# Three small jobs move from GpSimd to VectorE in a four-layer graph network kernel, with a new order of work

### Which function is being tuned?

```python
x = _layernorm(x + gcn(x, adj, weight, bias))           # norm_adj @ (x @ weight) + bias
x = _layernorm(x + attention1(x, w_qkv, w_proj, ...))   # 8 heads, scores masked by adj == 0, own layer norm inside
x = _layernorm(x + gru(x, adj, w3, u3, w4, w5, u5))     # three gated steps, all with adj @ h
x = _layernorm(x + attention3(x, Wq, Wk, Wv, Wo, ...))  # 8 heads, adj - 1 times 1e9 added to the scores
```

### What does the change do?

The remainder of a group's output (`out3`) is made by VectorE. So are the sums of `w3`, `w4`, `w5`, and the addition of the first row for the first three elements; the later elements' additions stay on GpSimd. That row is loaded after the first inputs and ahead of most weights. ScalarE scales the two query weights and halves `u5`, which VectorE did. Some nominal times are changed, and all of `RANK` was searched again, so the order of work differs everywhere.

```diff
-          "out1": 0.34}
+          "out1": 0.34, "out3": 0.34, "b0": 1.25}
...
-RANK = {"act a": -1.5, "act ax": 3, "act c": 4, "act hT": -1.5, "act hf": 0.5, "act k": 0.5, "act out0": -0.5,
...
+RANK = {"act a": -1.5, "act ax": 3, "act c": -4, "act hT": 6.5, "act hf": -5.5, "act k": 1, "act n2": 2,
...
-    for name in ("adj", "x0", "w0", "x1", "x2", "qkv1", "rest", "gru", "small", "rows"):
-        add("first", "SP", ("load", int(name[1])) if name[0] == "x" else ("raw", name))
+    for name in ("adj", "x0", "w0", "x1", "x2", "row", "qkv1", "rest", "gru", "small", "rows"):
+        add("first", "SP", ("load", int(name[1])) if name[0] == "x" else ("row", 0) if name == "row" else ("raw", name))
...
-            add("plain", "DVE", ("prep", "DVE", scaled), ("raw", loaded))
+            add("plain", "ACT", ("prep", "ACT", scaled), ("raw", loaded))
...
-        add("sums", "POOL", ("prep", "POOL", name), ("raw", "gru"))
-    add("sums_dve", "DVE", ("prep", "DVE", "u5"), ("raw", "gru"))
+        add("sums", "DVE", ("prep", "DVE", name), ("raw", "gru"))
+    add("sums_act", "ACT", ("prep", "ACT", "half_u5"), ("raw", "gru"))
...
-        add(pool, "POOL", ("pool", "scale", b), ("dve", "scale", b, NT - 1), ("row", row_at["scale", b]))
+        add(*((dve, "DVE") if b < STREAMS else (pool, "POOL")), added("scale", b), ("dve", "scale", b, NT - 1),
+            ("row", row_at["scale", b]))
...
-            add("out_pool", "POOL", ("pool", "out3", grp), ("act", "out2", grp))
+            add("out_dve", "DVE", ("dve", "out3", grp), ("act", "out2", grp))
...
+            def output_lo(grp):
...
+                wait_sig(dve, feat_hi[j], f"o{layer}{gh}", b)
+                k = dve.tensor_tensor(feat[j][:, LO, gh // HALVES, sl], o32[:, :],
+                                      feat[j][:, HI, gh // HALVES, sl].bitcast(F32), ALU.subtract)
+                out_lo[j].raised_by(k, f"o{layer}{gh}")
...
+            def first_row(b):
+                j = b % STREAMS
+                wait_sig(dve, nat_lo[j], f"x{NT - 1}", b)
+                dve.wait_ge(row_loaded, 16)
+                k = dve.tensor_tensor(res[j][:, :, :], res[j][:, :, :], wide(0, NT), ALU.add)
+                k.then_inc(first_added[j], 1)
```

More of the change, by code:

```diff
@@ L65 @@
 TO_PE = 0.2
-PREP_US = {"deg": 2.65, "mask1": 1.21, "mask3": 1.6, "warm": 3.6, "w3": 1.3, "w4": 1.3, "w4-w3": 1.3, "w5": 1.3, "dinv": 0.1, "pow": 1.05, "q1": 0.41, "q3": 0.41, "u5": 0.41,
+PREP_US = {"deg": 2.65, "mask1": 1.21, "mask3": 1.6, "warm": 3.6, "w3": 0.7, "w4": 0.7, "w4-w3": 0.7, "w5": 0.7, "dinv": 0.1, "pow": 1.05, "q1": 0.6, "q3": 0.6,
            "cols": 1.6, "bv": 0.6, "bo": 0.4, "hi_qkv1": 1.5, "lo_qkv1": 1.7,
            "lo_q3": 0.6, "hi_q3": 0.5, "bo_sum": 0.1}
-RAW_US = {"adj": (0.6, 4.9), "w0": (0.6, 6.7), "rows": (1.2, 3.0), "qkv1": (0.6, 8.4), "gru": (4.0, 9.0), "rest": (4.0, 8.7),
+RAW_US = {"adj": (0.6, 4.9), "w0": (0.6, 6.7), "rows": (1.2, 3.0), "qkv1": (0.6, 8.4), "gru": (4.0, 11.2), "rest": (4.0, 8.7),
           "small": (6.0, 3.5), "bo_sum": (0.6, 3.0)}
@@ L81, in nominal @@
     if kind == "prep":
-        return (PREP_US.get(key[2], 0.55) if key[1] == "POOL" or key[2] not in TURNED else 0.55), 0.2
+        return (PREP_US.get(key[2], 0.6) if key[2] not in TURNED or key[1] == "DVE" else 0.6), 0.2
     if kind == "load" and what < STREAMS:
@@ new lines @@
+RANK = {"act a": -1.5, "act ax": 3, "act c": -4, "act hT": 6.5, "act hf": -5.5, "act k": 1, "act n2": 2,
+        "act out0": -0.5, "act out2": -0.5, "act q": -9, "act r": -8, "act rh": 11, "act rows2": -10, "act x3T": 0.5,
+        "act z": 4, "act zt": -6.5, "dve a": 1, "dve ax": 1, "dve h": -14, "dve hT": 2.5, "dve mom_o": 2,
+        "dve norm_o": 4.5, "dve out1": 3, "dve out3": 0.5, "dve proj1": 1, "dve proj3": 6, "dve q": 6,
+        "dve res2": -2, "dve rh": -9, "dve rows2": -1, "dve scale": 3, "dve w0": -3, "dve x1T": -8.5, "dve x2T": -2,
+        "dve x3T": -2.5, "first ax 1": -100, "first ax 2": 300, "first beta": 200, "first k": 3, "first load": 300,
+        "first n0": 1, "first q": 33, "first scale 0": -10, "first scale 1": -3, "first scale 2": 0.5,
[3 rows of a table added]
+        "pool hf": 4, "pool oadd": 2, "pool out3": 0.5, "pool rstd": 5.5, "pool scale": -4, "prep adj0": 100,
+        "prep adj2": -100, "prep bo": 10, "prep deg": -30, "prep dinv": 3, "prep hi_k3": 2, "prep hi_o1": 3,
+        "prep hi_o3": -3, "prep hi_v3": 10, "prep lo_o1": 7, "prep lo_qkv1": -300, "prep lo_u5": 10,
+        "prep lo_w3": -10, "prep mask3": -300, "prep q1": -110, "prep w4": 110, "prep w4-w3": -30, "prep w5": 308,
+        "prep warm": 300, "pt": -2, "raw": 1.5, "recip": -0.5, "row": 0.5, "store": -1, "values 1": 2}
@@ L303, in adj_resnorm_kernel @@
         if scaled:
-            add("plain", "DVE", ("prep", "DVE", scaled), ("raw", loaded))
-        add("plain", "ACT", ("prep", "ACT", f"hi_{name}"), ("raw", loaded), *([("prep", "DVE", scaled)] if scaled else []))
+            add("plain", "ACT", ("prep", "ACT", scaled), ("raw", loaded))
+        add("plain", "ACT", ("prep", "ACT", f"hi_{name}"), ("raw", loaded), *([("prep", "ACT", scaled)] if scaled else []))
         add("plain", "DVE", ("prep", "DVE", f"lo_{name}"), ("prep", "ACT", f"hi_{name}"))
     for name in ("w3", "w4", "w4-w3", "w5"):
-        add("sums", "POOL", ("prep", "POOL", name), ("raw", "gru"))
-    add("sums_dve", "DVE", ("prep", "DVE", "u5"), ("raw", "gru"))
-    for name, ready in zip(turned, (("prep", "POOL", "w3"), ("prep", "POOL", "w4-w3"), ("prep", "POOL", "w5"), ("raw", "gru"),
-                                    ("prep", "DVE", "u5"))):
+        add("sums", "DVE", ("prep", "DVE", name), ("raw", "gru"))
+    add("sums_act", "ACT", ("prep", "ACT", "half_u5"), ("raw", "gru"))
+    for name, ready in zip(turned, (("prep", "DVE", "w3"), ("prep", "DVE", "w4-w3"), ("prep", "DVE", "w5"), ("raw", "gru"),
+                                    ("prep", "ACT", "half_u5"))):
         add("turned", "PE", ("prep", "PE", name), ready, opens=[("turn", name)])
@@ L320, in adj_resnorm_kernel, with added @@
     prepared += [("prep", "DVE", "mask3"), ("prep", "POOL", "cols"), ("raw", "bo_sum")]
-    for n, (what, of) in enumerate(ROWS):
-        add("rows", "SP", ("row", n), *([("pool", ROWS[n - 1][0], b) for b in ROWS[n - 1][1]] if n else [("raw", "w0")]),
+    def added(what, b):
+        return ("dve", "b0", b) if what == "scale" and b < STREAMS else ("pool", what, b)
+    for n, (what, of) in enumerate(ROWS[1:], 1):
+        add("rows", "SP", ("row", n), *[added(ROWS[n - 1][0], b) for b in ROWS[n - 1][1]],
             *([("raw", "bo_sum")] if what == "bo" else []))
@@ L345, in adj_resnorm_kernel @@
                 opens=[("w0", b, tp)])
-            add(dve, "DVE", ("dve", "w0", b, tp), ("pe", "w0", b, tp), ("pool", "scale", b),
+            add(dve, "DVE", ("dve", "w0", b, tp), ("pe", "w0", b, tp), added("scale", b),
                 frees=[("w0", b, tp)])
@@ L352, in adj_resnorm_kernel @@
             if layer == 3:
-                o_done = ("pool", "out3", block_at[1, b] * GROUPS + GROUPS - 1)
+                o_done = ("dve", "out3", block_at[1, b] * GROUPS + GROUPS - 1)
                 for tp in range(NT // 2):
@@ L440, in adj_resnorm_kernel @@
                 add(dve, "DVE", ("dve", "v", b, layer, tp), ("pe", "v", b, layer, tp), frees=[("v", b, layer, tp)])
-        o_done = [("pool", "out3", block_at[3, b] * GROUPS + GROUPS - 2 + tp) for tp in range(NT // 2)]
+        o_done = [("dve", "out3", block_at[3, b] * GROUPS + GROUPS - 2 + tp) for tp in range(NT // 2)]
         for tp in range(NT // 2):
@@ L466, in adj_resnorm_kernel @@
             add("rsum", "POOL", ("rsum", grp), ("recip", grp),
-                *([("pool", "out3", grp - 1)] if grp else []))
+                *([("dve", "out3", grp - 1)] if grp else []))
             for part in range(PARTS):
@@ L629, in adj_resnorm_kernel @@
         norm_ready = signals("norm_ready", [f"{n}{t}" for n in norms if n != "no" for t in range(NT)])
-        biased = signals("biased", ["b0", "beta", "bo"])
+        first_added = [sem(f"first_added{j}") for j in js]
+        biased = signals("biased", ["beta", "bo", "b0"])
         o_added = signals("o_added", [f"o{tp}" for tp in range(NT // 2)])
@@ L775, in _ @@
                     if n:
-                        step = {"scale": "b0"}.get(ROWS[n - 1][0], ROWS[n - 1][0])
+                        step = ROWS[n - 1][0]
                         for b in ROWS[n - 1][1]:
-                            wait_sig(sp, biased[b % STREAMS], step, b)
+                            if step != "scale":
+                                wait_sig(sp, biased[b % STREAMS], step, b)
+                            elif b < STREAMS:
+                                sp.wait_ge(first_added[b], 1)
+                            else:
+                                wait_sig(sp, biased[b % STREAMS], "b0", b - STREAMS)
                     if n == 2:
@@ L824, in _ @@
             prep_pool.raised_by(k, "ident")
```

(49 more changed lines are left out.)

### What does the profiler show before the change?

One profiled execution on the slowest core, in us unless ns is written; L12 is line 12 of the kernel. 1 busy time (PEld: TensorE's weight loads), 2 busy tenths in 40 slices (PEclk: granted clock), 3 DMA queues, 4 the chain that ended last, 5 costly groups with the idle time before them and its releaser, 6 DMA issues.

```text
span 2577.9 us, 50137 instructions
## 1 busy us (share of the span) xinstructions
PE 2528.7 (98%) x17401; PEld 2050.7 (80%) x17401; DVE 1926.8 (75%) x5483; ACT 1895.6 (74%) x4295; POOL 770.4 (30%) x1090
## 2 busy tenths in 40 slices
PE   7999999999999999999999999999999999999997
PEld 6767787888888888788888888888888888777775
DVE  7857768768587786868768587785877868676776
ACT  4867848869597785968869597685967869575677
POOL 3213141322323232242322424233232322423221
PEclk9999999999999999999999999999999999999999
DMA  4212212122121221303122131221303122021122
GB/s 142 61 25 46 50 45 53 42 54 53 45 67 30 57 48 46 77 20 78 34 56 58 29 74 37 56 51 45 77 20 67 37 55 67 21 50 27 32 48 70
DMA packets 91082, 132.14 MB, mean 51 GB/s; under 512 B 15921, under 2 KB 40146, under 8 KB 90834
## 3 DMA queue, kind: packets, MB, share of 16 engines
q1 hardware_dynamic: 90834, 128.94, 21.1%
HBM read 19.83 MB, written 8.39 MB: 11 GB/s over the span
## 4 chain that ended last, share of the span: by engine, by line
PE 92%; DVE 3%; ACT 2%; issue 1%; SPq 1%; POOL 1%; DMA 0%; ACTq 0%; POOLq 0%; DVEq 0%
PE bank L1432 18%; PE bank L1434 18%; PE bank L1433 18%; PE bank L1489 16%; PE bank L1504 9%; PE bank L1481 9%; PE bank L1509 2%; PE bank L1472 1%; PE bank L1542 1%; ACT probs L981 1%; DVE gate L1192 0%; DVE probs L1215 0%; DMA rows<-in_L_gnn_bias_dram 0%; ACT PT L990 0%; DVE vh L1281 0%
## 5 line engine op out<-in xcount | busy, mean ns | idle before, releaser
L981 ACT ACTIVATE probs<-probs,few 128x512 f32<-128x512 f32 x1024 | 734.0, 723 | 68.5 <-DVE few L1215 64.2
L1215 DVE CUSTOM_DVE_ANT_0 probs<-bank,mask 128x512 f32<-128x512 f32 x1024 | 676.1, 685 | 95.6 <-PE bank L1489 48.1
L1489 PE MATMUL bank<-ident,probs 128*128 128x128 f32 x4096 | 583.6, 273 | 14.1 <-ACT probs L981 12.4
L1489 PEld LDWEIGHTS bank<-ident,probs 128*128 128x128 f32 x4096 | 487.5, 141 | 88.0 <-issue 18.7
L1481 PE MATMUL bank<-stack 96*128 96x512 f32 x1024 | 422.2, 454 | 2.0 <-DMA stack<-qk 1.5
L990 ACT ACTIVATE PT<-bank 128x512 f32<-128x512 f32 x646 | 360.9, 595 | 65.3 <-PE bank L1509 51.5
L1226 DVE COPY PT<-bank 128x512 f32<-128x512 f32 x378 | 259.5, 687 | 67.7 <-PE bank L1509 34.8
L883 POOL TENSOR_TENSOR feat<-o,feat 128x256 fp32r<-128x256 f32 x128 | 95.2, 744 | 579.1 <-ACT feat L1003 566.9
L1432 PE MATMUL bank<-feat,W 128*128 128x512 f32 x640 | 258.7, 404 | 0.3 <-DVE feat L1182 0.2
L1434 PE MATMUL bank<-feat,W 128*128 128x512 f32 x640 | 253.1, 395 | 0.0
L1433 PE MATMUL bank<-feat,W 128*128 128x512 f32 x640 | 253.0, 395 | 0.0
(11 more groups left out here) (112 smaller groups left out, 4994.4 us busy)
## 6 DMA issues: line engine op xcount, KB each, us to landing
stack<-qk SPq DMA_DIRECT2D x768, 128.0 KB, 2.4
res<-in_x_dram SPq DMA_DIRECT2D x16, 512.0 KB, 3.9
out_dram<-res SPq DMA_DIRECT2D x16, 512.0 KB, 3.0
rows<-bo_sum SPq DMA_DIRECT2D x15, 128.0 KB, 2.9
rows<-in_L_gnn_bias_dram SPq DMA_DIRECT2D x14, 128.0 KB, 2.9
rows<-in_L_gnn_ln_beta_dram SPq DMA_DIRECT2D x14, 128.0 KB, 2.9
PT<-in_adj_dram SPq DMA_DIRECT2D x1, 1024.0 KB, 5.6
vh<-in_L_gnn_w_w_dram SPq DMA_DIRECT2D x2, 512.0 KB, 9.5
```

The costliest lines, as they stand in the source:

```text
L981: k = act.activation(p, p, ACT.Exp, bias=least[:, t % P_RING:t % P_RING + 1], scale=-1.0, accum_out=sums[:, grp % 2, q * HG + h:q * HG + h ...
L1215: k = dve.tensor_tensor_reduce(out=probs[:, t % P_RING, :], in0=place("scores", t)[:, :], in1=mask[:, half * QT + q, :], scale=1.0, scalar ...
L1489: k = pe.transpose(place("transpose", t)[:, m * P:(m + 1) * P], probs[:, t % P_RING, m * P:(m + 1) * P], ident[:, :])
```

### How long did it take before?

| what | before |
|---|---|
| median time, us | 2576.06 |
| profiled execution, us | 2579.7 |
| its span, us | 2577.9 |
| TensorE busy, us (share) | 2528.7 (98%) |
| VectorE busy, us (share) | 1926.8 (75%) |
| ScalarE busy, us (share) | 1895.6 (74%) |
| GpSimd busy, us (share) | 770.4 (30%) |
| chain that ended last | PE 92%, DVE 3%, ACT 2% |
| remainder of a group's output, GpSimd (L883) | x128, 95.2 us, mean 744 ns |

### Faster or slower?

The edit hardly moved the run time (-0.38%).

| | before | after |
|---|---|---|
| median, us (lowest to highest) | 2576.06 (2573.55 to 2578.19, 7 runs) | 2564.86 (2562.26 to 2569.86, 7 runs) |
| ratio, 95% interval | | 0.9962 [0.995, 0.9973] |
| profiled execution, us | 2579.7 | 2564.66 |

The kernel became 11.2 us faster. The profiled execution of before lay 3.6 us over its median, so the two spans differ by more: 2577.9 - 2562.9 = 15.0 us.

A forecast was written before the change was run, and what follows sets the result against it. The prediction took TensorE to bound the kernel. Its terms, 6 us for the head's wait, 1 us for clock and 3 us for filling and drain, summed to about 10 us: 2566 us, range 2555 to 2577.

The forecast's parts named there:

- The head bounds, the middle does not: Middle: TensorE busy 1197.28 of 1200 us, a couple of microseconds at most; time can be won in head, filling and drain.
- The weights are not what is late; GpSimd sits in the additions: Head: TensorE waits 8.10 us for GpSimd's first sum of weights, which comes after three first-row additions taking 7.87 us.
- The two engines hold each other up: Head: GpSimd's additions and VectorE's three subtractions seem to slow each other: 7.58 us, against 0.67 us for one alone.
- The row loaded earlier as a source of gain: Head: first row loaded earlier, a step beside moving additions and sums to VectorE; no size of its own.
- 5 to 6 us of the 8.10 us wait come back: Head: additions and sums on VectorE and the earlier row return 5 to 6 us of TensorE's 8.10 us wait.
- A shorter wait gives back 1 us of clock: Head: matmuls after the wait run at 0.74 mean clock; a shorter wait gives back perhaps 1 us more.
- The new ranks and the shorter remainder take 3 us in the filling and the drain: Of TensorE's idle 10.2 us (130 to 300 us) and 3.5 us (2540 to 2560 us), some 3 us may go.
- VectorE's extra load brings new gaps, 2582 us: Rival, in filling: score tiles wait behind VectorE's additions, sums, remainders; 12 to 15 us new gaps, 2582 us; chance slower 0.07.

The follow-up runs named there:

- the last two experiments: Kernel before with GpSimd's sums ahead of its additions, 2570.30 us; kernel before with only the three first additions moved to VectorE, 2566.66 us.

### Why was the prediction right, and where it was not?

The forecast was 2566 us, 10 us gained, in 2555 to 2577; 2564.86 us was measured. The main cause of the outcome is the three first-row additions that moved from GpSimd to VectorE. With them alone moved in the kernel before, in its old order and with the row loaded late, the kernel took 2566.66 us against 2574.71 us; with additions and sums put back on GpSimd and the row loaded late again in the kernel after, it took 2573.18 us.

That the sum of 10 us came so near is in part luck. By the profiled executions the idle time of the first 50 us fell by 4.2 us where 6 were forecast, the clock gave 6.7 us where 1 was forecast, and the filling gave 3.5 us and the drain nothing where 3 were forecast for both.

- *The head bounds, the middle does not.* Right. From 1200 to 2400 us TensorE was busy 1197.28 us before and 1196.66 us after, and the lead of the score tiles (by how much a given one starts earlier than in the kernel before), read at every 64th tile from 192 on and at 1008, stays between 10.9 and 13.9 us.
- *The weights are not what is late; GpSimd sits in the additions.* Right. With the sums ahead of the additions, the first sum started at 22.87 us instead of 31.42 us.
- *The two engines hold each other up.* Right, and stronger than the forecast had it. With only the row loaded early, the additions ran beside other work of VectorE: twelve scalings took 9.13 instead of 4.83 us, a one-input scaling 2.61 instead of 0.42 us, one of the additions took 3.32 us where the median of that kind is 2.40 us, and the kernel gained nothing (2577.24 against 2575.79 us). Remainders with one input in a PSUM bank were not slowed: in the kernel before two of them took 1.28 us with an addition beside the second, and 1.28 us with additions and sums on VectorE and nothing beside them. The Trainium skill, page SBUF — State Buffer, section Who interferes with whom, says: "A DVE instruction with two SBUF inputs contends with a GpSimd instruction that reads SBUF". The trace agrees: 128x512 subtractions with both inputs in SBUF took up to 2.82 us beside an addition of 2.4 to 2.8 us, and 0.67 us alone.
- *The row loaded earlier as a source of gain.* Wrong as a cause by itself; the forecast named it among three steps and gave it no price of its own. With only the load moved the kernel stayed at 2577.24 us, and with the load late and the jobs moved the gain was there. The new order needs the row early because VectorE makes its first addition at 13.89 us.
- *5 to 6 us of the 8.10 us wait come back.* Nearly: the wait became one of 3.31 us, and the first score tile came 5.4 us earlier. What is left of it is the end of a chain that the forecast didn't have: GpSimd waited 19.09 us for a row of biases to land, ScalarE 7.94 us for GpSimd's norm steps behind them, VectorE 4.19 us for ScalarE. For the head a better place exists: with additions and sums behind VectorE's other work in the old order, the first score tile came 7.7 us earlier, though the whole kernel was no faster (2567.84 us).
- *A shorter wait gives back 1 us of clock.* This is the term that was mis-sized, and most of what it lacked lies behind the head. In the profiled executions 6.7 of the 15.0 us are TensorE's busy time, for the same matmuls. The windows below lie on the stretches of 1.2 GHz (granted clock 0.50), of the kernel before:

```profile
28.79:39.03 10.24, 5.76 (x27) 5.79 (x28) 5.66 (x11) 1.12 (x2) 9.18 (x11) 0.50 0.09 14
124.37:127.78 3.41, 3.41 (x32) 1.60 (x34) 3.41 (x11) 0.71 (x3) 1.37 (x3) 0.50 0.47 103
138.02:141.43 3.41, 3.41 (x10) 2.67 (x9) 1.78 (x5) 2.04 (x7) 1.36 (x2) 0.50 0.22 51
257.49:260.90 3.41, 3.41 (x13) 2.72 (x12) 2.71 (x10) 3.23 (x9) 0.61 (x1) 0.50 0.61 137
414.50:417.91 3.41, 3.41 (x12) 2.73 (x11) 3.33 (x9) 3.41 (x10) 2.06 (x5) 0.50 0.34 77
2264.52:2267.94 3.42, 3.42 (x9) 2.65 (x9) 2.68 (x6) 1.18 (x4) 0.00 (x0) 0.50 0.75 165
```

  and of the kernel after:

```profile
34.17:40.99 6.82, 5.42 (x25) 5.46 (x26) 6.49 (x11) 5.81 (x11) 0.00 (x0) 0.50 0.00 0
122.92:126.33 3.41, 3.32 (x15) 3.17 (x16) 2.54 (x8) 3.35 (x8) 0.00 (x0) 0.50 0.89 200
```

  TensorE worked 22.8 us in the former and 8.7 us in the latter; by an estimate 2.4 GHz would have taken about half (in the first of them 128x256 matmuls follow each other at 0.21 us, at a granted clock of 1.00 in the kernel after at 0.12 us): 11.4 against 4.4 us lost, 7.0 us less. One more stretch lies in the drain of each, with 1.7 us of work before and none after. That accounts for the 6.7 us. It is not the doing of one execution: the mean granted clock was 0.993 to 0.996 in the 35 executions of before beside the experiments and 0.996 to 0.998 in the 7 of after.

  The first stretch of each begins in the long wait of the head and holds nearly the same work, 5.76 and 5.42 us, so the shorter wait itself gave back only 0.2 us. Just ahead of each of the other five of before, TensorE had idled 1.1 to 4.2 us in all; of the like one is left after, and the forecast had no term for them. With only the additions moved, in the old order, the lead of the score tiles shows their worth: it is 7.0 us at tile 0 and still 7.1 us at tile 44, and then goes up four times, to 9.1 us by tile 52, 10.6 us by tile 96, 12.3 us by tile 148 and 13.8 us by tile 900, each time where the kernel before went through one of these stretches. In the profiled executions, then, about half of what the three additions gave is idle time and clock of the head, and the other half is clock behind it. Why the clock no longer falls at those four places, no run shows.
- *The new ranks and the shorter remainder take 3 us in the filling and the drain.* Right for the filling, wrong for the drain. From 100 to 300 us TensorE's idle time fell by 3.5 us, while in the old order with additions and sums moved it stayed at 12.1 us (200 - 187.93), so that piece belongs to the new order. The drain stayed at 15.6 us. The remainder's move is not part of it: back on GpSimd it left the kernel at 2566.50 us, and TensorE idle for 8.5 us from 100 to 300 us. With additions and sums back on GpSimd the new order still gained some 3 us, 0.9986 [0.9976, 0.9995] of before. But beside the moved jobs it adds nothing that can be measured: in the total it can't be told from the old one with the additions and sums moved: 0.9962 [0.995, 0.9973] and 0.9962 [0.9947, 0.9977].
- *VectorE's extra load brings new gaps, 2582 us.* Didn't happen: 53 us more on VectorE, 77% of the span, and TensorE stayed full in the middle. The remainder takes 0.42 us there, where 0.35 us was forecast.

What stays open is how the loss by the additions splits between their place in GpSimd's queue and their blocking of VectorE. With the queue turned round the kernel took 2570.30 us, about half the gain, but with an interval that reaches no change; one of its ten executions, at a granted clock of 0.95, took 2590.18 us, the other nine 2569.15 to 2573.80 us.

### What carries over to other kernels?

That GpSimd is idle doesn't make a long two-input operation on SBUF free there: price it with what it does to VectorE's SBUF work beside it, and move that operation rather than the load that it waits for. When a wait is removed, look which engine has the next one: with the row loaded early, TensorE's 8 us wait for GpSimd became a 7 us wait for VectorE. In a kernel whose first engine is 98% busy, read idle time and clock together; here 8.3 us less of idle time came with 6.7 us of clock.

### What did the runs show of the hardware that was not expected?

- TensorE's busy share hides the clock: 17401 matmuls took 2528.7 us and 2522.0 us, and both pages say 98%.
- The mean granted clock differs from one execution of a kernel to the next, and much of the scatter goes with it. The 16 executions of before beside the last two experiments ran from 2572.64 us (mean granted clock 0.996) to 2579.59 us (0.993); those of after from 2562.26 us (0.998) to 2569.86 us (0.996). At 2570 us, 0.001 of mean clock is, by an estimate from these numbers, 2.6 us of TensorE at full clock.
- A one-input operation of VectorE was held up by GpSimd as well: the scaling of 128x512 in SBUF took 2.61 us beside an addition of GpSimd and 0.42 us alone. The Trainium skill, page GPSIMD Engine Reference, section Key points, names contention with VectorE instructions "in a 2-port perf mode or with two SBUF inputs". The rows agree for two inputs; in which mode the one-input operation ran no row shows, but it was held up.
